# Routed experts with resident weights, token-stationary 128-slot tiles and scattered results

## The edit

Blocks of slots shrink from 256 to 128 (71, 71 and 75 tiles). All experts' weights of a layer are loaded into SBUF ahead of the expert phase (under the projection, the attention or the soft experts), and matmuls address them by the owner's number in a register. The token tile is the stationary operand and the weights stream as columns; the hidden tile is then transposed on TensorE (layer 3's biases are added on VectorE from rows broadcast over the partitions). The token row carries its destination in four more words, written by an iota; results are scattered by GpSimd with an indirect DMA to rows in token order, and the collecting phase loads them by plain DMAs. Empty slots carry an index out of bounds; there are three zeroed buffers instead of one. Layer 1's sends move from the short convolution to the solve phase. A short phase at the start transposes layer 3's bias columns into rows.

```diff
-SLOTS = 256
-
-
-FEW_LEFT = 20
+SLOTS = 128
+ROW = P + 4
+NOWHERE = 1 << 20
...
-def send_tile(pool, m, t, sent):
-
-    for k in range(2):
+def write_destinations(pool, m, k):
+
+    return pool.iota(m.T[:, :, P:ROW].bitcast(I32), pattern=[[P, NT], [0, ROW - P]], base=k * NT * P, channel_multiplier=1)
+
+
+def send_rows(pool, m, first, last, sent, named):
+
+    for n in range(first, last):
+        k, t = divmod(n, NT)
+        if t == 0:
+            if k == 1:
+                pool.wait_ge(sent, NT * 16)
+            write_destinations(pool, m, k).then_inc(named, 1)
+            pool.wait_ge(named, k + 1)
         pool.indirect_dma_start(m.rows_in, bass.IndirectOffsetOnAxis(m.SLOT[:, k, t:t + 1], 0), m.T[:, t, :], None).then_inc(sent, 16)
...
+def routed_phase(nc, phase, m, n_experts, nf, w, w_loaded, n_loads, act_fn, sent, up_bias=None, down_bias=None):
     E = n_experts
     N_BLOCKS = blocks_of_slots(E)
+    RING = 8
+    HALF = nf * P
+    ONE_BANK = 2 * HALF <= 512
+    UPS, TURNS, DOWNS = 2, 2 if ONE_BANK else 1, 2 if ONE_BANK else 1
     with Scope(nc, phase) as s:
+        tok = s.sb("tok", [P, RING, ROW])
+        xt = s.sb("xt", [P, 2, P])
+        g = s.sb("g", [P, 2, HALF])
+        raw = s.sb("raw", [P, 2, 2, HALF]) if up_bias is not None else None
+        h = s.sb("h", [P, 2, HALF])
+        ht = s.sb("ht", [P, 2, HALF])
+        y = s.sb("y", [P, RING, P])
+        turned, down, h_turned = s.banks("turned", TURNS), s.banks("down", DOWNS), s.banks("h_turned", 2)
+        up = [s.banks(f"up{k}_", 1 if ONE_BANK else 2) for k in range(UPS)]
+        value = lambda j: up[j % UPS][0][:, 0:HALF]
+        gated = lambda j: up[j % UPS][0][:, HALF:2 * HALF] if ONE_BANK else up[j % UPS][1][:, 0:HALF]
+        tok_loaded, stored = ([s.sem(f"{x}{q}") for q in range(RING)] for x in ("tok_loaded", "stored"))
+        turned_ready, xt_ready, up_ready, raw_ready, value_ready, g_ready, h_ready, h_turned_ready, ht_ready, down_ready, y_ready = map(
+            s.sem, ("turned_ready", "xt_ready", "up_ready", "raw_ready", "value_ready", "g_ready", "h_ready", "h_turned_ready", "ht_ready", "down_ready", "y_ready"))
         block = s.enter_context(nc.Block())
+        def reached(eng, sem, value):
+            if value > 0:
+                eng.wait_ge(sem, value)
+        def owner(eng, j):
+            return eng.value_load(m.OWNER[0:1, j:j + 1], min_val=0, max_val=E - 1)
+        def stages(turn, ups, mid, downs):
+            for i in range(N_BLOCKS + 3):
+                for stage, j in ((turn, i), (ups, i - 1), (mid, i - 2), (downs, i - 3)):
+                    if stage is not None and 0 <= j < N_BLOCKS:
+                        stage(j)
         @block.sync
         def _(sp):
+            sp.wait_ge(sent, 2 * NT * 16)
+            for j in range(N_BLOCKS):
+                reached(sp, stored[j % RING], 16 * (j // RING))
+                sp.dma_start(tok[:, j % RING, :], m.rows_in[j * SLOTS:(j + 1) * SLOTS, :]).then_inc(tok_loaded[j % RING], 16)
+        @block.gpsimd
+        def _(pool):
+            for j in range(N_BLOCKS):
                 q = j % RING
+                pool.wait_ge(y_ready, j + 1)
+                pool.indirect_dma_start(m.rows_out, bass.IndirectOffsetOnAxis(tok[:, q, P:P + 1].bitcast(U32), 0), y[:, q, :], None,
+                                        bounds_check=2 * NT * P - 1, oob_is_err=False).then_inc(stored[q], 16)
             for q in range(RING):
+                pool.wait_ge(stored[q], 16 * ((N_BLOCKS - q + RING - 1) // RING))
         @block.tensor
         def _(pe):
             def turn(j):
                 pe.wait_ge(tok_loaded[j % RING], 16 * (j // RING + 1))
+                reached(pe, xt_ready, j - TURNS + 1)
+                pe.transpose(turned[j % TURNS][:, 0:P], tok[:, j % RING, 0:P], m.ident[:, :]).then_inc(turned_ready, 1)
+            def ups(j):
+                e = owner(pe, j)
                 pe.wait_ge(xt_ready, j + 1)
+                reached(pe, h_ready, j - UPS + 1)
+                if ONE_BANK:
+                    pe.matmul(up[j % UPS][0][:, :], xt[:, j % 2, :], w[:, bass.ds(e, 1), 0:2 * HALF].rearrange("p a n -> p (a n)"),
+                              start=True, stop=True).then_inc(up_ready, 1)
+                else:
+                    for k in (1, 0):
+                        last = pe.matmul(up[j % UPS][k][:, 0:HALF], xt[:, j % 2, :],
+                                         w[:, bass.ds(e, 1), k * HALF:(k + 1) * HALF].rearrange("p a n -> p (a n)"), start=True, stop=True)
+                    last.then_inc(up_ready, 1)
+            def mid(j):
+                pe.wait_ge(h_ready, j + 1)
+                reached(pe, ht_ready, j - 1)
                 for f in range(nf):
+                    last = pe.transpose(h_turned[j % 2][:, f * P:(f + 1) * P], h[:, j % 2, f * P:(f + 1) * P], m.ident[:, :])
+                last.then_inc(h_turned_ready, 1)
+            def downs(j):
+                e = owner(pe, j)
+                pe.wait_ge(ht_ready, j + 1)
+                reached(pe, y_ready, j - DOWNS + 1)
                 for f in range(nf):
+                    last = pe.matmul(down[j % DOWNS][:, 0:P], ht[:, j % 2, f * P:(f + 1) * P],
+                                     w[:, bass.ds(e, 1), (2 * nf + f) * P:(2 * nf + f + 1) * P].rearrange("p a n -> p (a n)"),
+                                     start=(f == 0), stop=(f == nf - 1))
                 last.then_inc(down_ready, 1)
+            pe.wait_ge(w_loaded, 16 * n_loads)
+            stages(turn, ups, mid, downs)
         @block.scalar
         def _(act):
             def keep_xt(j):
                 act.wait_ge(turned_ready, j + 1)
+                reached(act, up_ready, j - 1)
+                act.activation(xt[:, j % 2, :], turned[j % TURNS][:, 0:P], ACT.Copy).then_inc(xt_ready, 1)
+            def gate(j):
+                if up_bias is None:
+                    act.wait_ge(up_ready, j + 1)
+                    src = gated(j)
+                else:
+                    act.wait_ge(raw_ready, j + 1)
+                    src = raw[:, j % 2, 1, :]
+                reached(act, h_ready, j - 1)
+                act.activation(g[:, j % 2, :], src, act_fn).then_inc(g_ready, 1)
+            def keep_ht(j):
+                act.wait_ge(h_turned_ready, j + 1)
+                reached(act, down_ready, j - 1)
+                act.activation(ht[:, j % 2, :], h_turned[j % 2][:, 0:HALF], ACT.Copy).then_inc(ht_ready, 1)
+            stages(keep_xt, gate, keep_ht, None)
         @block.vector
         def _(dve):
+            def join(j):
+                if up_bias is None:
+                    dve.wait_ge(g_ready, j + 1)
+                    reached(dve, h_turned_ready, j - 1)
+                    dve.tensor_tensor(h[:, j % 2, :], value(j), g[:, j % 2, :], ALU.mult).then_inc(h_ready, 1)
+                    return
+                e = owner(dve, j)
+                dve.wait_ge(up_ready, j + 1)
+                for k, src, ready in ((1, gated(j), raw_ready), (0, value(j), value_ready)):
+                    dve.tensor_tensor(raw[:, j % 2, k, :], src, up_bias[:, bass.ds(e, 1), k * HALF:(k + 1) * HALF].rearrange("p a n -> p (a n)"),
+                                      ALU.add).then_inc(ready, 1)
+                dve.wait_ge(g_ready, j + 1)
+                dve.wait_ge(value_ready, j + 1)
+                reached(dve, h_turned_ready, j - 1)
+                dve.tensor_tensor(h[:, j % 2, :], raw[:, j % 2, 0, :], g[:, j % 2, :], ALU.mult).then_inc(h_ready, 1)
             def keep_y(j):
                 dve.wait_ge(down_ready, j + 1)
+                reached(dve, stored[j % RING], 16 * (j // RING))
+                if down_bias is None:
+                    dve.tensor_copy(y[:, j % RING, :], down[j % DOWNS][:, 0:P]).then_inc(y_ready, 1)
                 else:
+                    e = owner(dve, j)
+                    dve.tensor_tensor(y[:, j % RING, :], down[j % DOWNS][:, 0:P], down_bias[:, bass.ds(e, 1), :].rearrange("p a n -> p (a n)"),
+                                      ALU.add).then_inc(y_ready, 1)
+            if up_bias is not None:
+                dve.wait_ge(w_loaded, 16 * n_loads)
+            stages(None, join, None, keep_y)
...
 def collect_mix_phase(nc, phase, m, rows, shared=None):
...
         block = s.enter_context(nc.Block())
         flat = lambda t, n: t[:, :, :].rearrange("p t d -> p (t d)")[:, n * 512:(n + 1) * 512]
 
-        @block.gpsimd
-        def _(pool):
+        @block.sync
+        def _(sp):
             for n in range(NB):
-                for t in range(n * TPB, (n + 1) * TPB):
-                    for k in range(2):
-                        pool.indirect_dma_start(rows[:, k, t, :], None, m.rows_out, bass.IndirectOffsetOnAxis(m.SLOT[:, k, t:t + 1], 0)).then_inc(collected[n], 16)
+                for k in range(2):
+                    at = (k * NB + n) * 512
```

(120 more changed lines are left out.)

128 lines of the change are left out of this document (40 added, 88 removed).

## What the kernel has to compute

```python
# per token x (width 128), experts e of the two best by the router's logits
h = act(x @ W_gate[e] (+ b)) * (x @ W_up[e] (+ b))   # hidden width 256, 256, 384; SiLU, SiLU, GELU
y[e] = h @ W_down[e] (+ b2[e])
ffn = share[e0] * y[e0] + share[e1] * y[e1]          # layer 3 adds a shared expert
x = x + silu(ffn) * mixer                            # as the kernel forms it
```

## The kernel as it stood

| what | value |
|---|---|
| median of 3 runs | 5896.18 us |
| the profiled execution's span | 5882.2 us |
| TensorE matmul busy | 4048.7 us (69%) |
| VectorE busy | 2524.7 us (43%) |
| ScalarE busy | 1457.1 us (25%) |
| GpSimd busy | 762.9 us (13%) |
| expert phases: token loads, first to last issue | 2291.7 to 5769.1 us, 121 loads |
| TensorE idle until a token load landed | 430.4 us |

### Profiler output for the unedited kernel

One profiled execution on the slowest core, in us unless ns is written; L12 is line 12 of the kernel. 1 busy time (PEld: TensorE's weight loads), 2 busy tenths in 40 slices (PEclk: granted clock), 3 DMA queues, 4 the chain that ended last, 5 costly groups with the idle time before them and its releaser, 6 DMA issues. The chain is left out here.

```text
span 5882.2 us, 74556 instructions
## 1 busy us (share of the span) xinstructions
PE 4048.7 (69%) x25530; PEld 2708.6 (46%) x25530; DVE 2524.7 (43%) x5373; ACT 1457.1 (25%) x2854; POOL 762.9 (13%) x775
## 2 busy tenths in 40 slices
PE   7994489952327933534999999999854237697652
PEld 4653367740315412433555555555544125575551
DVE  5556421144465954115444444444311449312113
ACT  4451233332000021112333333333211142242111
POOL 0000000007202002022000000000001366000004
PEclk9997689976559966876999999999977569699886
DMA  2000000000110001220000000000022000001332
GB/s 78 1 0 0 6 11 11 7 1 30 29 29 0 0 3 38 83 72 26 3 4 4 2 4 2 4 4 2 26 81 76 27 26 1 8 7 46 100 100 71
DMA packets 151918, 150.29 MB, mean 26 GB/s; under 512 B 50012, under 2 KB 126568, under 8 KB 151144
## 3 DMA queue, kind: packets, MB, share of 16 engines
q1 hardware_dynamic: 139496, 123.47, 7.4%
q0 software_dynamic: 12288, 25.19, 1.5%
HBM read 108.23 MB, written 40.37 MB: 25 GB/s over the span
## 5 line engine op out<-in xcount | busy, mean ns | idle before, releaser
L2204 DVE COPY decayed_pt<-decayed_tr 128x512 f32<-128x512 f32 x512 | 354.0, 691 | 721.8 <-PE decayed_tr L2090 711.2
L2161 ACT ACTIVATE decayed_pr<-decayed_sd,decayed_shift 128x512 f32<-128x512 f32 x512 | 365.8, 715 | 914.1 <-DVE decayed_shift L2212 710.9
L2083 PE MATMUL decayed_sc<-decayed_k,decayed_q 32*128 32x512 f32 x1024 | 573.9, 643 | 0.8 <-DVE decayed_top L2207 0.8
L2101 PE MATMUL decayed_av<-decayed_pt,decayed_v 128*32 128x128 f32 x4096 | 543.0, 276 | 0.0
L2101 PEld LDWEIGHTS decayed_av<-decayed_pt,decayed_v 128*32 128x32 f32 x4096 | 405.8, 109 | 85.7 <-issue 85.7
L441 PE MATMUL experts_up<-experts_xt,experts_w 128*128 128x256 f32 x1140 | 390.8, 509 | 0.0
L2090 PEld LDWEIGHTS decayed_tr<-all_ident,decayed_pr 128*128 128x128 f32 x2048 | 220.5, 142 | 354.9 <-issue 306.2
L429 PE MATMUL experts_turned<-all_ident,experts_tok 128*128 128x128 f32 x242 | 66.6, 367 | 430.4 <-DMA experts_tok<-rows_in 430.4
L2207 DVE CUSTOM_DVE_ANT_0 decayed_sd<-decayed_sc,decayed_decay 128x512 f32<-128x512 f32 x512 | 348.4, 681 | 3.1 <-PE decayed_sc L2083 3.1
L2090 PE MATMUL decayed_tr<-all_ident,decayed_pr 128*128 128x128 f32 x2048 | 334.2, 286 | 0.0
L441 PEld LDWEIGHTS experts_up<-experts_xt,experts_w 128*128 128x128 f32 x1140 | 294.1, 268 | 55.7
(11 more groups left out here) (469 smaller groups left out, 6702.4 us busy)
## 6 DMA issues: line engine op xcount, KB each, us to landing
experts_w<-in_L_experts SPq DMA_DIRECT2D x78, 384.0 KB, 3.2
experts_w<-in_L_experts SPq DMA_DIRECT2D x43, 579.0 KB, 3.6
experts_tok<-rows_in SPq DMA_DIRECT2D x121, 128.0 KB, 2.1
rows_out<-experts_y SPq DMA_DIRECT2D x121, 128.0 KB, 1.8
rows_in<-linear_zero SPq DMA_DIRECT2D x43, 128.0 KB, 1.8
experts_w<-in_L_experts SPq DMA_DIRECT2D x8, 514.0 KB, 3.3
experts_b<-in_L_experts_b SPq DMA_DIRECT2D x43, 64.0 KB, 3.7
moe_w<-in_L_moe SPq DMA_DIRECT2D x4, 514.0 KB, 3.6
```

The source lines that it names most:

```text
L2083: pe.matmul(sc[u % 2][:, :], q[rows, slot, qt * P:(qt + 1) * P], k[rows, slot, :], start=True, stop=True).then_inc(sc_ps, 1)
L2101: last = pe.matmul(av[slot][32 * h:32 * h + 32, qt * P:(qt + 1) * P], v[:, slot, t, h, :], pt[:, u % 2, t * P:(t + 1) * P], start=(t == 0) ...
L2161: act.activation(pr[:, u % PR, :], sd[:, u % SD, :], ACT.Exp, bias=shift[:, kk, at:at + 1], accum_out=total[:, kk, at:at + 1]).then_inc(ex ...
L2204: dve.tensor_copy(pt[:, u % 2, :], tr[u % 2][:, :]).then_inc(pt_ready, 1)
```

## Forecast, written ahead of the run

The prediction took a loop of waits, no engine, to bound the expert stages; gains of 110 + 110 + 100 + 135 + 45 less 12 made 488 us, so about 5410 us, range 5290 to 5550.

## On the chip

Faster: a run takes 11.2% less time than it did.

The changed kernel takes 5228.7 us (median of 4 runs, 5227.89 to 5229.71) against 5895.85 us before: a ratio of 0.8878, 95% interval 0.8845 to 0.8911, so 667 us less. Of the four runs of the kernel before one took 8678.48 us, far above the other three (5852.28 to 5896.18 us), and the ratio leaves it out. The forecast was 5410 us with a range of 5290 to 5550: the direction was right, and the gain was larger than the range allowed. The profiled execution spans 5227.9 us against 5882.2 us, 654.3 us less.

The account below looks back on a forecast made before the run.

Parts of the forecast that it names:

- waits for tokens: Expert stages before: a loop of waits sets 8.15 us per 256-slot block, 318 us in layers 1 and 2 each.
- the price of a tile: Changed expert stages: 2.7 us per tile in layers 1 and 2, about 3.6 in layer 3; gains 110, 110, 100 us.
- a better clock: Changed expert stages: a busier TensorE should get a better clock than in the 3.4 us tile estimate; no separate size.
- The register loads: Changed expert stages: two register loads per tile take back some of the clock's gain; no separate size.
- Collecting: Collecting in three layers: plain transfers and mixing take about 45 us instead of gathers' 90 us per layer; gain 135 us.
- Layer 1's sends: Layer 1's short convolution: it waits for 64 sends, which the solve should hide; gain 45 us.
- Extra work: Added work outside the expert loop: bias rows and larger zeroing cost about 12 us.
- The way to lose: Expert stages: register loads and slowed scatters hold a tile at 6.5 us, total about 6120 us; chance of slower 0.01.

## Afterwards

### Why the forecast had the direction right and the gain too small

**The main cause, waits for tokens, was named rightly.** The prediction said that a loop of waits, store a block, then ask for the tokens three blocks on, then wait for them in TensorE's program order, set the pace at 8.15 us per 256-slot block. The kernel before with nothing changed but its rings of tokens, weights and results, five buffers instead of three, went from 5895.9 to 5315.46 us, 580 of the 667 us that the change brought. With the rings of tokens and results alone deepened it took 5477.27 us, with the weight ring alone 5876.05 us. And the changed kernel with its rings of tokens and results cut from eight to five took 5736.16 us, with expert stages (1072.0 us) longer than before the change (1003.7 us). So the gain of the expert stages comes from tokens, and behind them weights, being asked for early enough; resident weights are one way to have the second. The new form of the matmuls was not needed for it: the old form with deep rings has shorter expert stages, 426.2 us against the changed kernel's 553.6 us.

**The step that failed is the price of a tile.** The prediction took 2.7 us for a tile of layers 1 and 2 and 3.6 us in layer 3, stages of 200 and 280 us. Measured: (2397.8 - 2244.8) / 70 = 2.19 us and (5175.3 - 4963.8) / 74 = 2.86 us, stages of 164.5, 163.6 and 225.5 us. It had priced TensorE's work at 3.4 us a tile, by a row of four 256-column matmuls that took 3.10 us. The window of just that row in the kernel before (length; busy us and instructions of PE, PEld, DVE, ACT, POOL; granted clock, DMA share, GB/s) shows at which clock:

```profile
2406.95:2410.05 3.10, 3.10 (x11) 2.56 (x11) 0.42 (x1) 0.77 (x2) 0.00 (x0) 0.60 0.13 48
```

The granted clock was 0.60 there, near the lower of the levels of 1.2 and 2.4 GHz and below the stage's mean of 0.80; TensorE had idled 3.66 us for tokens just before. With the wait gone the clock is 1.00, and the same matmuls took 1.89 us in the old kernel with deep rings, close to 3.10 x 0.60 = 1.86. In a new tile the up matmul takes 1.12 us where 1.55 was assumed, the transposes 0.38 + 0.27 instead of 1.0, the down matmuls 0.61 instead of 0.8, and as they overlap TensorE is busy for 1.89 us. The prediction said that a busier TensorE should get a better clock and that register loads take some of it back, and gave neither a size; the 2.7 us allowed too little for the clock. The Trainium skill's page "TensorE: Matmul & The Clock Gate", section "What's actually happening", puts the rule so: the default state is throttled, and activity releases the throttle. The traces agree: 0.80 in the old stage of layer 1, 1.00 without the wait, 0.74 when the shorter rings brought the wait back. The expert stages gave 450.1 us where 320 were forecast, 130 of the 179 us by which the gain was missed. A smaller error went the other way: 8.15 us was one block, and over layer 1's stage a block took (2592.3 - 2303.9) / 38 = 7.59 us, so the stage was put at 318 us where it took 300.6.

**The register loads were real.** The prediction let them take some of the clock's gain back. In a kernel that leaves out the look-up of a tile's owner, with owners fixed at build time, the three stages lost 38.8, 34.1 and 38.0 us, about 0.5 us per tile, and the kernel took 5110.5 us. Without them a tile of layer 1 takes (2353.7 - 2237.4) / 70 = 1.66 us. With 0.5 us for the loads, the prediction's 2.7 us leave 2.2 us for the rest of the tile, and it is this part that was put too high.

**Collecting:** 135 us forecast from gathers replaced by plain loads, 146.5 us measured (49.5, 50.4 and 46.6). It now takes 40 to 46 us a layer where 45 were put.

**Layer 1's sends:** 45 us forecast, 67.5 us measured between the beta phase and the experts. The forecast set the busy time of 55 sends, 96.1 us, against 48.4 us of VectorE's taps; nine more sends and the gaps between them were left out, and in the trace VectorE waited 67.7 us for the phase to end. With the changed kernel's sends put back beside the short convolution it took 5256.14 us, only 27 us more. The other 40 us match one send of 42.13 us in the kernel before, which the forecast read only as part of a mean of 1.75 us: the other 54 sends of its row average (96.1 - 42.13) / 54 = 1.00 us. No run took that send alone away. Under the solve the sends cost nothing that shows: from GpSimd's first product to the end of the last load's issue the solve takes 207.1 us with them and 206.8 us before.

**Extra work:** 12 us forecast for bias rows and zeroing, without a row for it; the stretch up to layer 1's beta phase went from 1312.4 to 1321.5 us, 9.1 us more.

**The way to lose did not come:** the prediction feared register loads and scatters slowed to 1.75 us, a tile of 6.5 us and a kernel of 6120 us. The scatters took 0.97 us each, at most 1.06 us, beside VectorE; the 1.75 us was the mean that held the one long send, and a tile took 2.19 to 2.86 us.

**What the change left on the table.** Its expert stages sum to 553.6 us; the old form with rings of five, its weights stationary and streamed for each block, needs 426.2 us. The register loads (110.9 us) are most of the 127.4 us between them. A kernel with the old stages and deep rings, its results scattered to token order for the new collecting, and the moved sends was not run.

### What to carry to other kernels

Where an engine idles on a load in every turn of a loop, count how many turns ahead that load is asked for, after which event, and what stands in program order in between; deepen the ring by a buffer or two before changing a layout. A ring is only as deep as what is left after the pipeline's own stages: behind a skew of three stages, eight buffers hid all loads but the first (2.19 us a tile), and five left TensorE waiting (4.50 us a tile). When a wait is taken away, price the work left over by rows at the clock that the engine will then have, not by rows from the stage that waits: here 1.89 us instead of 3.10 us for the same matmuls. And look for an outlier before using a mean: one send of 42.13 us made 1.75 us out of 1.00 us.

### What the runs showed of the hardware

- **One indirect send can be held for tens of microseconds beside VectorE.** In the kernel before and in its three variants with deeper rings (all three rings; tokens and results; weights) one of the 64 sends of layer 1's tokens took 42.13, 49.28, 42.13 and 42.12 us, where an ordinary one takes 0.97 us, and each time it ended 0.8 to 0.9 us after the last multiply-add (tap) of VectorE's short convolution. The Trainium skill's page "SBUF — State Buffer", section "SBUF: two separate sides", tells of such a stall: descriptors of a DMA that GpSimd issues are made on GpSimd, which is locked out of a port pair that it shares with VectorE while VectorE runs an operation in a mode that takes this pair. The end of the stall agrees with that; whether the taps run in such a mode, no row here shows. But in the changed kernel with the sends put back beside the same taps, with the sends in another order, rows of 132 words and the sums in another buffer, no send took more than 1.42 us; which of these makes the difference was not tried.
- **A register load from SBUF in TensorE's stream is not free:** it took 0.30 us, with 0.15 us for the register operation behind it. Two loads per tile, with the addresses that use them, cost 0.48 to 0.55 us per tile in a stage where TensorE is the limit, and the profile showed only 0.29 us of it as idle time. The load and the register in the addresses were left out together, so which of them costs more is open.
- **The memory path had room:** in the old kernel with rings of five, streaming weights, tokens and results for each block ran at 229 GB/s with the DMA engines 0.77 busy, against 83 GB/s with rings of three, when tokens were asked for late.
